# A norm's bias added to the residual per tile, and eighteen output buffers in place of six

## The edit

Per-tile adds and eighteen buffers.

The three adds of `ln_b` over six tiles become eighteen over one tile, each behind its own tile's norm. `o1` grows from 6 to 18 tiles, in a part of `big` that is free by then, and ScalarE's wait for stores is left out.

```diff
-        o1 = view(big, 0, GT, D)
+        o1 = view(big, 0, TILES, D)
...
-            for g in range(GROUPS):
-                pool.wait_ge(S("x3_ready"), (g + 1) * GT)
-                nc.gpsimd.tensor_tensor(h[:, g * GT:(g + 1) * GT, :], h[:, g * GT:(g + 1) * GT, :], rowv[:, 4, :].unsqueeze(1).to_broadcast([P, GT, D]), ALU.add).then_inc(S("h3_ready"), 1)
+            for t in range(TILES):
+                pool.wait_ge(S("x3_ready"), t + 1)
+                nc.gpsimd.tensor_tensor(h[:, t, :], h[:, t, :], rowv[:, 4, :], ALU.add).then_inc(S("h3_ready"), 1)
...
-            pool.wait_ge(S("h3_ready"), GROUPS)
+            pool.wait_ge(S("h3_ready"), TILES)
             for t in range(TILES):
                 pool.wait_ge(S("o1_ready"), t + 1)
-                nc.gpsimd.tensor_tensor(o1[:, t % GT, :], o1[:, t % GT, :], h[:, t, :], ALU.add).then_inc(S("out_ready"), 1)
+                nc.gpsimd.tensor_tensor(o1[:, t, :], o1[:, t, :], h[:, t, :], ALU.add).then_inc(S("out_ready"), 1)
...
                 for t in (2 * p_, 2 * p_ + 1):
-                    if t >= GT:
-                        act.wait_ge(S(f"out_st{t % GT}"), 16 * (t // GT))
-                    nc.scalar.activation(o1[:, t % GT, :], psum[:, t % GT, 0:D], ACT.Identity, bias=mvg[:, t % GT, 0:1], scale=rg[:, t % GT:t % GT + 1]).then_inc(S("y_read"), 1)
+                    nc.scalar.activation(o1[:, t, :], psum[:, t % GT, 0:D], ACT.Identity, bias=mvg[:, t % GT, 0:1], scale=rg[:, t % GT:t % GT + 1]).then_inc(S("y_read"), 1)
```

More of the change, by code:

```diff
@@ L509, in _ @@
                 if t < TILES - 1:
-                    sp.dma_start(out.rearrange("s b d -> b s d")[t * GB:(t + 1) * GB, :, :], o1[:, t % GT, :]).then_inc(S(f"out_st{t % GT}"), 16)
+                    sp.dma_start(out.rearrange("s b d -> b s d")[t * GB:(t + 1) * GB, :, :], o1[:, t, :]).then_inc(S(f"out_st{t % GT}"), 16)
                 else:
-                    sp.dma_start(out.rearrange("s b d -> b s d")[SEQ - LASTB:SEQ, :, :], o1[0:LASTB * IMAGES, t % GT, :]).then_inc(S(f"out_st{t % GT}"), 16)
+                    sp.dma_start(out.rearrange("s b d -> b s d")[SEQ - LASTB:SEQ, :, :], o1[0:LASTB * IMAGES, t, :]).then_inc(S(f"out_st{t % GT}"), 16)
             for n in range(GT):
@@ L1565, in gain5 @@
                     dve.wait_ge(S("y_read"), t + 1)
-                    nc.vector.tensor_tensor(o1[:, t % GT, :], o1[:, t % GT, :], rowv[:, 3, :], ALU.mult).then_inc(S("o1_ready"), 1)
+                    nc.vector.tensor_tensor(o1[:, t, :], o1[:, t, :], rowv[:, 3, :], ALU.mult).then_inc(S("o1_ready"), 1)
             for p_ in range(TILES // 2 + 2):
```

## The computation

```python
def _L1_ffn_ref(x, attn_mask, Wg, Wq, bq, Wkv, bkv, Wo, bo, ln_g, ln_b):
    ...
            y = t + outs
            mu = jnp.mean(y, axis=-1, keepdims=True)
            var = jnp.var(y, axis=-1, keepdims=True)
            yn = (y - mu) * jax.lax.rsqrt(var + 1e-05) * ln_g + ln_b
            return jnp.transpose(yn, (1, 0, 2))
...
    h = h + _L1_attn_ref(_layernorm(h, axis=-1), L1_attn_wq, L1_attn_wk, L1_attn_wv, L1_attn_wo_w, L1_attn_wo_b)
    h = h + _L1_ffn_ref(_layernorm(h, axis=-1), L1_ffn_attn_mask, L1_ffn_Wg, L1_ffn_Wq, L1_ffn_bq, L1_ffn_Wkv, L1_ffn_bkv, L1_ffn_Wo, L1_ffn_bo, L1_ffn_ln_g, L1_ffn_ln_b)
    return h
```

## Where the time went without the edit

| | before |
|---|---|
| device time, median of 3 (lowest to highest) | 1166.39 us (1163.44 to 1167.92) |
| profiled execution's span | 1165.9 us |
| TensorE / VectorE / ScalarE / GpSimd busy | 86% / 59% / 37% / 28% |
| GpSimd adding `ln_b` (line 589) | 3 x 3434 ns = 10.3 us |
| GpSimd's final add (line 600) | 18 x 808 ns |
| ScalarE idle on stores in the last norm (line 962) | 2.4 us |
| granted TensorE clock, 1028 to 1048 us / 1048 to 1060 us | 1.00 / 0.67 |

### Profiler output for the unedited kernel

The page is one execution under the profiler, slowest core; times in us unless marked ns, Lnnn a source line. Parts: engine busy times, 40 slices in busy tenths (PEclk is TensorE's granted clock), DMA queues, the critical chain, the costliest instruction groups (busy, mean ns, idle before and its releaser), DMA issues.

```text
span 1165.9 us, 22393 instructions
## 1 busy us (share of the span) xinstructions
PE 1001.4 (86%) x7332; PEld 805.0 (69%) x7332; DVE 684.1 (59%) x1612; ACT 435.4 (37%) x900; POOL 326.6 (28%) x238
## 2 busy tenths in 40 slices
PE   7489979998379999999999999499799999685764
PEld 6368867777268888888888888255466666564533
DVE  0466636667754444444444444498589888454556
ACT  1135555564012222222222221144577667253314
POOL 0000000212442624246331500460444444121104
PEclk9789989999689999999999999799799999796977
DMA  7401144322255234143130000263011111200243
GB/s 275 152 27 53 46 147 150 97 87 71 99 170 190 75 113 152 45 150 139 47 138 28 28 28 19 86 187 97 29 42 41 33 35 41 89 4 32 88 156 111
DMA packets 68780, 104.85 MB, mean 90 GB/s; under 512 B 15093, under 2 KB 53717, under 8 KB 66365
## 3 DMA queue, kind: packets, MB, share of 16 engines
q1 hardware_dynamic: 52189, 55.50, 15.4%
q0 software_dynamic: 5904, 34.61, 8.2%
q10 hardware_dynamic: 10608, 13.68, 3.2%
HBM read 74.60 MB, written 30.41 MB: 90 GB/s over the span
## 4 chain that ended last, share of the span: by engine, by line
PE 64%; DVE 17%; issue 7%; DMA 5%; ACT 4%; POOL 1%; DVEq 0%; SPq 0%; ACTq 0%; POOLq 0%
PE psum L1765 20%; PE psum L1780 10%; PE psum L1618 6%; PE psum L1855 4%; PE psum L1773 3%; DVE work L1359 2%; PE psum L1880 1%; DMA h_scratch<-wexp 1%; PE psum L1893 1%; PE psum L1682 1%; PE psum L1993 1%; PE psum L1935 1%; DVE work L1067 1%; DVE work L1066 1%; DMA wexp<-in_w_qkvf 1%
## 5 line engine op out<-in xcount | busy, mean ns | idle before, releaser
L1251 DVE TENSOR_TENSOR work<-work,psum 128x512 f32<-128x512 f32 x86 | 59.2, 688 | 213.9 <-ACT work L747 213.9
L1765 PE MATMUL psum<-w_high,xT_high 128*128 x344 | 139.4, 405 | 1.1 <-DVE xT_low L1245 1.1
L1765 PE MATMUL psum<-w_low,xT_high 128*128 x344 | 135.2, 393 | 0.0
L1765 PE MATMUL psum<-w_high,xT_low 128*128 x344 | 134.7, 392 | 0.0
L747 ACT ACTIVATE work<-psum 128x512 f32<-128x512 f32 x86 | 51.6, 600 | 206.9 <-PE psum L1765 206.9
L1780 PE MATMUL psum<-w_high,hidT_high 128*128 x344 | 103.6, 301 | 0.6 <-DVE hidT_low L1258 0.6
L1780 PE MATMUL psum<-w_high,hidT_low 128*128 x344 | 96.0, 279 | 0.0
L1780 PE MATMUL psum<-w_low,hidT_high 128*128 x344 | 96.0, 279 | 0.0
L550 POOL TENSOR_TENSOR w_low<-big,w_high 128x6144 fp32r<-128x6144 f32 x7 | 94.2, 13460 | 0.6
L548 POOL CAST w_high<-big 128x6144 fp32r<-128x6144 f32 x7 | 37.3, 5325 | 188.0 <-PE psum L1780 178.2
L1765 PEld LDWEIGHTS psum<-w_low,xT_high 128*128 128x128 f32 x344 | 64.8, 189 | 14.8
(11 more groups left out here) (294 smaller groups left out, 2279.0 us busy)
## 6 DMA issues: line engine op xcount, KB each, us to landing
big<-in_w_gu POOLq DMA_DIRECT2D x7, 2048.0 KB, 8.1
work<-v_scratch SPq DMA_DIRECT2D x32, 256.0 KB
big<-in_w_down POOLq DMA_DIRECT2D x7, 1024.0 KB, 11.0
work<-slot_in_scratch SPq DMA_DIRECT2D x43, 128.0 KB, 2.0
slot_out_scratch<-work ACTq DMA_DIRECT2D x43, 128.0 KB, 1.7
v_scratch<-work SPq DMA_DIRECT2D x18, 256.0 KB, 2.0
work<-in_rope SPq DMA_DIRECT2D x18, 192.0 KB, 2.4
work<-in_patches SPq DMA_DIRECT2D x4, 768.0 KB, 7.5
```

The source lines that it names most:

```text
L1251: nc.vector.tensor_tensor(hid[:, s, :], sil[:, s, :], psum[:, 2 * s + 1, :], ALU.mult).then_inc(S("hid_ready"), 1)
L1765: m = nc.tensor.matmul(psum[:, 2 * half + a, :], f32r(x_[:, s, k, :]), f32r(w_[:, ds(at + k * 2 * F + a * F + half * 512, 512)]), start=(k ...
```

## Timing with the edit

Run time stayed within half a per cent, down by 0.26%.

| | before | after |
|---|---|---|
| device time, median of 20 (lowest to highest) | 1167.6 us (1163.44 to 1169.28) | 1164.28 us (1159.4 to 1169.8) |
| ratio after / before, 95% interval | | 0.9974 (0.9963 to 0.9985) |
| profiled execution's span | 1165.9 us | 1160.1 us |
| GpSimd adding `ln_b` (line 589) | 3 x 3434 ns | 18 x 724 ns = 13.0 us |
| VectorE's short step (line 1430, now 1428), nine of them | 4.1 us | 1.4 us |

The kernel became 0.26% faster, about 3.0 us (1167.6 x 0.0026), between 1.8 and 4.3 us by the interval. The two spans differ by 5.8 us, which is more. The profiled execution of after took 1161.97 us of device time, 2.3 us less than the median, so what it gains must not be read as the typical gain.

What follows compares the result with a forecast made beforehand. Tile pairs were taken to be held twice by VectorE's short step waiting for a long GpSimd add. From 1166.4 us, 2.6 (stalls), 1 (clock) and 0.3 (buffers) came off: 1162.5 us, range 1158.5 to 1165.6.

Steps and rivals of the forecast that it cites:

- The main cause: Pairs around the bias add: two short VectorE steps wait for long GpSimd adds; both stalls gone, -2.6 us.
- The rival that the short adds would hit every pair: Short GpSimd adds delay every pair's 2-element step: up to 6.1 us against 2.6 saved, about 1170 us; no chance given.
- The clock: TensorE after the second stall: unbroken work might return some 3 us; less than an even chance, about 1 us counted.
- The buffers: Last norm: eighteen output buffers end ScalarE's 2.4 us wait for stores, bringing only about 0.3 us.
- The reason given: Last norm: VectorE's pairs set the pace up to 1153, then GpSimd's six adds in a row; neither is shortened.

## Looking back

### Why the prediction was right, and which term was off

**The main cause, as predicted.** The kernel became about 3.0 us faster because two waits of VectorE are gone, and with them a fall of TensorE's clock. VectorE's 2-element `scalar_tensor_tensor`, the last step before each pair's norm, had to wait twice for the end of a GpSimd add over six tiles: 1.47 us each instead of 0.16. The prediction took 2 x 1.31 = 2.6 us off for it. After the change all nine steps take 0.16 us, and the evenly spaced pairs stay 3.89 us apart. Splitting the add alone gave a ratio of 0.9967 (0.9949 to 0.9985), the buffers alone 0.9990 (0.9970 to 1.0010), and the whole change 0.9974 (0.9963 to 0.9985).

**Why the step waited,** the prediction only read off the end times: the step ended when the add did. The runs show what it depends on. With adds of 4 and 9 tiles the waits became 0.23 and 1.91 us among the evenly spaced pairs, and each held step ended within 0.03 us of the add. With the long adds kept and the step written as two instructions with one tensor input each, there was no wait at all (0.33 us for the two). With the long adds moved into the router's softmax, its two operations on two SBUF tensors took 3.46 and 2.24 us instead of 0.46, while copies and reductions beside them were not touched. The Trainium skill, page "SBUF — State Buffer", section "Who interferes with whom", says that a VectorE instruction with two SBUF inputs contends with a GpSimd instruction that reads SBUF; its section "SBUF: two separate sides" says that whichever of the two starts first holds the shared ports for its whole length. The traces agree in each of these cases, by the numbers just given.

**The rival that the short adds would hit every pair** (up to about 1170 us) did not come true: they end 2.62 us behind a short step, and the next is due at 3.89. Each took 0.72 us, where the prediction had counted 0.84 from the final adds. Leaving the add out altogether made the stretch from the first short step to the copy of the router's logits no shorter (33.87 us against 33.86 with the split alone).

**The clock was the term that was mis-sized.** The prediction gave less than an even chance that the clock would hold behind the second wait, and counted 1 us. From the first short step to the copy of the router's logits took 38.56 us before and 33.19 after; second traces gave 38.55 and 33.20. Of the 5.4 us, 2.6 are the waits, and the 2.7 us left all lie behind the second one: from the end of that step to the copy took 13.06 us before and 10.31 after. In the 4 us behind the wait the granted clock was 0.60 of full speed before and 1.00 after, and four product matmuls took 1.48 us before and 0.88 after. So the clock gave 2.7 us, not 1.

**What was left out: time lost again later.** That stretch alone, 5.4 us shorter in the traces, is more than the 3.0 us measured in the time. The record shows where the rest probably went, but not why. First, the profiled executions of after were shorter than most: 1161.97 and 1160.98 us against a median of 1164.28. Second, the twenty executions of after spread from 1159.4 to 1169.8 us, and the three shortest had a mean granted clock of 0.935 to 0.936, the three longest 0.926 to 0.928. Third, the stage between the router's selection and the last norm took 61.4 to 62.4 us in five traces (three with both waits and the two of after), in which every group of 24 projection matmuls on the chain that ended last took at most 1.72 us; in the eight other traces, all of kernels without that pair of waits, it took 62.5 to 66.1 us, and at least one group took 2.63 to 3.13 us at a granted clock of 0.50 to 0.62. Two of these eight executions stood at the median of their kernel: with the split alone 1163.81 us (median 1163.73), and with the add left out 1164.80 us (median 1164.84). In them the stage took 63.42 and 63.16 us, 0.8 to 2.1 us more than in the five. So a typical execution of after probably loses that much there, though neither traced one did. Whether the earlier arrival makes such groups more frequent stays open. So the total came out near the forecast, 3.0 us against the 3.9 that the prediction took off, partly by luck: the clock's gain among the pairs was counted too low and its loss in the later stage not at all, and the two errors go opposite ways. The forecast of 1162.5 us also started from 1166.4, the median of three executions of before, where that of twenty is 1167.6.

**The buffers** were put at 0.3 us. The stretch from GpSimd's first final add to its last six took 11.73 and 11.90 us in two traces of before and 11.67 and 11.68 in two of after; with the ring of six kept and the adds of `ln_b` made over 4 tiles it took 11.68 too. So they were worth 0 to 0.2 us, and ScalarE's 2.4 us of waiting for stores was almost all off the path. The reason given, that VectorE set the pace of the pairs and GpSimd's six adds of 0.84 us the end, fits: with the last two adds moved to VectorE, the stretch from the first final add to the end of the last went from 16.71 to 16.32 us.

### What to carry to other kernels

Look among the short instructions for one that sometimes takes many times its usual duration, and check whether it ends together with an instruction of another engine; a group's mean hides it (451 ns here, made of seven times 160 and two times 1468). Where GpSimd works beside VectorE's chain, cut its work so that each piece fits between two steps that read two SBUF tensors, or give those steps a single SBUF input: moving the last four products' input to PSUM took them from 3.00 to 1.56 us. A deeper ring is worth little where its waits lie on an engine with slack (0 to 0.2 us here), and a gain read from one pair of traces should be held against the medians.

### What the runs showed of the hardware that was not expected

- Short waits of VectorE went with a fall of TensorE's clock: behind two waits of 1.31 us, 13 us apart, the granted clock was 0.60 to 0.64 for 4 us in three traces of three, and without the waits the stretch up to the copy of the router's logits became 2.7 us shorter beyond the waits themselves. With one wait of 1.91 us in the same stretch (adds of 9 tiles, one trace) the clock was still 1.00 from 1044 to 1052 us.
- Contention slows both sides when the two engines alternate: GpSimd's last adds took 0.84 to 0.88 us each beside VectorE's products of two SBUF tensors and 0.72 beside products that read one input from PSUM; the products took 0.75 and 0.39 us.
- A `tensor_scalar` on one element per partition, its factor from an SBUF pointer, ran beside a GpSimd add without a wait (0.33 us for two).
